# Attention on TensorE: the weighted sum of one pair and the transposes of the next exchanged in each slot

### What is the reference?

```python
x = x + L0(x)            # a 512x512 matrix per sequence, chosen by adapter id
# L1: 32 query heads, 8 key heads, D = 128, 512 cached keys and 32 new ones
q, k, v = x @ Wq.T, x @ Wk.T, x @ Wv.T        # q and k also RMS-normed and rotated
k_all = concatenate([k_cache[block_table], k])
v_all = concatenate([v_cache[block_table], v])
scores = where(valid, q @ k_all.T * SCALE, -1e30)
probs = softmax(scores)
x = x + (probs @ v_all) @ Wo.T
x = x + L2(x)            # a 32x32 matrix per sequence
x = x + L3(x)            # a 512x512 matrix with gated low-rank experts
```

### What does the change do?

The two last parts of TensorE's slot change places; all instructions and all waits stay as they are, each with its part. The prologue and the epilogue of the stage call the same function, so they change with it.

```diff
             def slot(t, n, do_scores, do_turn, do_values):
                 p = TP * t + n
                 if do_scores:
                     scores(t, n)
+                if do_values:
+                    values(p - 3, (n - 3) % TP, 2 * t + (n - 3) // (2 * HK) + 1)
                 if do_turn:
                     turn_probs(p - 2, n - 2)
-                if do_values:
-                    values(p - 3, (n - 3) % TP, 2 * t + (n - 3) // (2 * HK) + 1)
```

### What did one profiled run look like?

The page is one execution under the profiler, slowest core; times in us unless marked ns, Lnnn a source line. Parts: engine busy times, 40 slices in busy tenths (PEclk is TensorE's granted clock), DMA queues, the critical chain, the costliest instruction groups (busy, mean ns, idle before and its releaser), DMA issues.

```text
span 1349.0 us, 27955 instructions
## 1 busy us (share of the span) xinstructions
PE 1234.5 (92%) x8104; PEld 1077.2 (80%) x8104; DVE 964.5 (71%) x2000; ACT 835.3 (62%) x1758; POOL 685.6 (51%) x661
## 2 busy tenths in 40 slices
PE   2889998899999999989999999999898989699998
PEld 0567786688779999989898998989898988588873
DVE  6367886688518988989898988889898952233362
ACT  2156687688638777777777777777777752222310
POOL 0246788788404666767576766667576720000000
PEclk9889999999999999999999999999999999799999
DMA  8999658754443868686877878677868764655101
GB/s 344 412 341 324 247 174 253 251 172 147 138 136 112 278 223 281 228 281 222 283 239 252 270 237 278 218 264 237 290 202 279 250 193 164 194 146 154 34 1 62
DMA packets 205693, 297.13 MB, mean 220 GB/s; under 512 B 17444, under 2 KB 165284, under 8 KB 197540
## 3 DMA queue, kind: packets, MB, share of 16 engines
q1 hardware_dynamic: 186306, 228.27, 50.9%
q0 software_dynamic: 18432, 67.12, 14.4%
q10 hardware_dynamic: 866, 0.79, 0.2%
HBM read 249.98 MB, written 46.14 MB: 220 GB/s over the span
## 4 chain that ended last, share of the span: by engine, by line
PE 36%; POOL 26%; issue 20%; DMA 5%; SPq 4%; DVE 4%; ACT 3%; POOLq 1%; DVEq 0%; ACTq 0%
PE proj_ps L811 15%; POOL probs L586 14%; PE acc L923 10%; POOL vt L540 9%; DMA vt<-vcache,v_now 3%; PE acc L960 2%; PE l_ps L799 2%; PE o_ps L895 2%; PE turn_ps L821 2%; POOL v_now L535 1%; PE s_ps L871 1%; SPq L360 1%; SPq L517 1%; DMA o_raw<-o_scratch 1%; PE pt_ps L881 1%
## 5 line engine op out<-in xcount | busy, mean ns | idle before, releaser
L586 POOL TENSOR_TENSOR probs<-probs,inverse 128x544 f32<-128x544 f32 x256 | 280.5, 1096 | 269.2 <-DVE inverse L1141 264.3
L895 PE MATMUL o_ps<-probs_t,vt 128*128 128x128 f32 x2560 | 333.2, 278 | 44.3 <-DMA vt<-vcache,v_now 43.5
L895 PEld LDWEIGHTS o_ps<-probs_t,vt 128*128 128x128 f32 x2560 | 308.9, 193 | 51.0 <-issue 25.6
L1122 DVE TENSOR_TENSOR k_lo<-kt,k_hi 128x544 fp32r<-128x544 f32 x256 | 339.5, 1326 | 1.5 <-ACT k_hi L690 1.5
L733 ACT ACTIVATE probs_t<-pt_ps 128x640 f32<-128x640 f32 x256 | 180.4, 705 | 162.3 <-PE pt_ps L881 162.1
L741 ACT ACTIVATE probs<-probs,low 128x544 f32<-128x544 f32 x256 | 189.5, 740 | 0.3 <-DVE low L1144 0.3
L1144 DVE CUSTOM_DVE_ANT_0 probs<-s_ps,mask 128x544 f32<-128x544 f32 x256 | 180.8, 706 | 9.1 <-PE s_ps L871 9.1
L881 PE MATMUL pt_ps<-const,probs 128*128 128x128 f32 x1280 | 183.8, 275 | 0.1
L811 PE MATMUL proj_ps<-w_hi,x1t_hi 128*128 128x512 f32 x384 | 163.0, 425 | 13.4 <-DVE x1t_lo L1051 9.8
L540 POOL DMA_INDIRECT vt<-vcache,v_now x128 | 164.2, 1283 | 20.5 <-issue 7.8
L871 PE MATMUL s_ps<-k_hi,q_hi 128*128 128x288 f32 (+1 forms) x512 | 169.3, 331 | 3.5 <-DVE low L1144 3.1
(11 more groups left out here) (103 smaller groups left out, 2020.3 us busy)
## 6 DMA issues: line engine op xcount, KB each, us to landing
kt<-kcache SPq DMA_DIRECT2D x512, 128.0 KB, 4.2
w_sb<-w SPq DMA_DIRECT2D x33, 1024.0 KB, 10.9
w_raw<-wqkv SPq DMA_DIRECT2D x22, 1024.0 KB, 6.0
qk_scratch<-staged SPq DMA_DIRECT2D x80, 256.0 KB, 3.1
q_raw<-qk_scratch SPq DMA_DIRECT2D x32, 512.0 KB, 4.8
o_scratch<-o_sb SPq DMA_DIRECT2D x31, 512.0 KB, 4.5
o_raw<-o_scratch SPq DMA_DIRECT2D x7, 2048.0 KB, 12.0
wo_raw<-wo SPq DMA_DIRECT2D x8, 1024.0 KB, 5.1
```

The lines of the kernel that those rows point to most:

```text
L586: pool.tensor_tensor(probs[:, r, 0:KEYS], probs[:, r, 0:KEYS], inverse[:, r:r + 1].to_broadcast([P, KEYS]), ALU.mult)\
L895: last = pe.matmul(o_ps[n % 2][:, 0:P], vt[:, c, j, hk * D:(hk + 1) * D], probs_t[:, n % 2, j * P:(j + 1) * P], start=(j == 0), stop=(j == ...
L1122: dve.tensor_tensor(k_lo[:, r].rearrange("d (a b) -> d a b", b=PSIZE), kt[:, c, :, hk * PSIZE:(hk + 1) * PSIZE], k_hi[:, r].bitcast(F32).r ...
```

### What were the times without the change?

| | |
|---|---|
| median of 3 runs | 1349.25 us (1340.32 to 1356.73) |
| profiled execution, its span | 1349.0 us |
| TensorE busy (PE) | 1234.5 us, 92% |
| TensorE weight loads (PEld) | 1077.2 us, 80% |
| VectorE busy (DVE) | 964.5 us, 71% |
| ScalarE busy (ACT) | 835.3 us, 62% |
| GpSimd busy (POOL) | 685.6 us, 51% |
| moved by DMA | 297.13 MB, mean 220 GB/s |

### What happened to the run time?

New time over old: 1.0716, so slower.

The changed kernel takes 1441.8 us (median of 4 runs, 1438.48 to 1450.09) against 1347.19 us before (median of 4 runs, 1340.32 to 1356.73): a ratio of 1.0716, 95% interval 1.0671 to 1.0762. It is slower by about 95 us. The profiled execution has a span of 1448.3 us, 99.3 us more than the 1349.0 us before, at the same granted TensorE clock (0.976 and 0.977 of full speed).

A forecast was written before the change was run, and what follows sets the result against it. TensorE was taken to set the attention stage's pace, with slots slowing from 2.63 to 3.02 us: 1349 + 100 for slots - 20 for gathers = 1429 us. Predicted 1428 us, 1402 to 1456 us in 8 of 10 cases.

The forecast's parts named there:

- the moved dependence, from the copy to the weighted sum: TensorE's weighted sum waits for ScalarE's copy, starting 1.65 us behind the transposes: 2.98 us a slot, 90 us over 256 slots.
- a second loop through the exponential: Late copy in ScalarE's queue delays exp, `low`, scores and weighted sum: 5.86 us for two slots, 2.93 each.
- The term that was off in both: TensorE's weighted sum, taken as 1.33 us in the direct wait and in the loop through exp.
- the slot before takes 2.63 us throughout: TensorE's attention slot before the change: scores 0.76, transposes 0.54, weighted sum 1.33, without a gap, 2.63 us.
- splitting q adds about 0.5 us where it falls: In two slots of eight the split of q, about 0.5 us, makes the exp loop bind; 3.02 us a slot taken.
- slower slots would shorten the wait for the gathers: TensorE's waits for the gathers of vt: slower slots give them more time, crediting 20 of 35.8 us.
- The way out that was named: ScalarE's copy hides behind the scores, TensorE stays gapless at 2.63 us, about 1345 us; chance within 1% 0.05.

### Why was the prediction right, and which of its steps were wrong?

The main cause, shown: the exchange put the weighted sum of pair p-3 (1.11 us on TensorE) into a loop of dependences two slots long. The loop is: the transposes of a pair; ScalarE's copy of them, at the head of its slot; the split of k and the exponential behind it in the same queue; `inverse` and `low` on VectorE, whose slot waits for that exponential before it takes `low`; the scores, which need `low` as there is one `s_ps`; the weighted sum; the transposes. It takes 5.64 us for two slots in the changed kernel, 2.82 us each, where TensorE's own work is 2.42 us. Without the weighted sum it would take 5.64 - 1.11 = 4.53 us, 2.27 a slot, and hide behind TensorE. The exchange made a second, shorter loop as well: the transposes, the copy, the weighted sum that waits for it, the next transposes, 2.72 us a slot, which is also more than 2.42.

With the copy moved behind the exponential, which opens the longer loop, the changed kernel fell from 1441.8 to 1373.3 us; over the whole stage the seven slots of eight without the gathers' wait went from 647.0 to 608.6 us (559.4 before the change), all at the 2.72 to 2.74 us of the shorter loop, and the slot with that wait gave the rest. With the weighted sum taken one pair later, which opens the direct wait for the copy, those seven stayed at 640.5 us, and only the gathers' wait went (1391.5 us in all). With both edits it took 1287.9 us, and its slots, by the pair's place in its sequence of eight, were back at means of 2.39 to 2.63 us.

A copy at the head of ScalarE's slot can delay an exponential that doesn't use it because the exponential comes behind it: in the changed kernel ScalarE idled 260.0 us ahead of the copies (162.1 before). The Trainium skill, "PSUM — Partial Sum Buffer", section "Engine vs sequencer instructions", says that the queues of ScalarE, VectorE and GpSimd are strict first-in-first-out. The trace agrees: in one slot of the changed kernel the copy starts at 814.16 us, the split of k at 814.77 and the exponential at 815.31, in the order of the program.

Point by point:

- That the change is slower, by about 80 us (1428 us, range 1402 to 1456): right. Measured 1441.8 us, 95 us more than the 1347.2 us beside it.
- That the moved dependence, from the copy to the weighted sum, is what costs, with a second loop through the exponential "about as long": both loops are real. Their ranks were wrong. The direct wait was put first with 2.98 us a slot, the loop through the exponential second with 2.93. Measured they are 2.72 us (alone in the kernel with the copy last) and 2.82 us. The longer one paces the stage.
- The term that was off in both is the weighted sum, taken as 1.33 us from its weights to the next ones. It is 1.11 us; with it the two sums come to 2.76 and 2.82 us, in the measured order. The 1.33 was read off a slot that was called gapless and wasn't: there `low` ended at 806.65 us and the scores' weights came at 806.76, so VectorE, behind a split of q, had set that slot. In a slot of the kernel before that TensorE sets, `low` had ended at 816.41 us, 0.19 us ahead of the scores' weights. It shows the 1.11 us, from 815.49 to 816.60, and 2.41 us from transposes to transposes (timeline of the kernel before):

```profile
814.96 0.56 PEld L881 LDWEIGHTS pt_ps<-const,probs 128*128 128x128 f32 x5
...
815.49 1.20 PEld L895 LDWEIGHTS o_ps<-probs_t,vt 128*128 128x128 f32 x10
...
816.33 0.08 DVE L1144 DVE_READ_ACCUMULATOR2_ANT low<- 128x1 f32 x1
...
816.60 0.19 PEld L871 LDWEIGHTS s_ps<-k_hi,q_hi 128*128 128x128 f32 x1
...
817.37 0.57 PEld L881 LDWEIGHTS pt_ps<-const,probs 128*128 128x128 f32 x5
```

- That the slot before takes 2.63 us throughout: wrong. By the pair's place in its sequence of eight, the mean slot is 2.40 to 2.49 us in four of the seven places without the gathers' wait and 2.56 to 2.65 in the other three. The start was too high by 0.12 us in the mean (559.4 us over 223 slots is 2.51 us) and the end too high by as much (3.02 us forecast; 647.0 us over as many slots is 2.90), so the difference, 0.39 us forecast and 0.39 us measured, came out right by luck, through two errors that cancel.
- That splitting q adds about 0.5 us where it falls: right in size, 3.44 us against 2.92 in the usual long slot, but it shows in one slot of eight, where two were expected.
- That slower slots would shorten the wait for the gathers, by 20 of 35.8 us: wrong. Against 35.8 us before, 32.2 us are left; by the slots, 57 us (134.3 us in the 32 slots that hold the wait, less 32 x 2.42) became 51 (what issuing the gathers a slot earlier removed). The 14 to 16 us too much that this step credited are as much as the 14 us by which the forecast fell short. Two things nearly cancelled. With slower slots, 2.76 us passed from the end of the last gather's issue to the transposes of the sequence's first pair, where it was 1.17. But the exchange also brought the first weighted sum of a sequence nearer to those transposes: 1.61 us behind their first weights (0.85 + 0.76), where it was a slot and the next transposes, 2.42 + 0.54 = 2.96 (the prediction had 2.63 there, without the next transposes, and no term rested on it). So the weighted sum is due 4.37 us behind the issue, where it was due after 4.13, and it started only after 6.1 us in the mean, where it was 5.8.
- The way out that was named, a copy early enough to hide behind the scores, didn't come about: even with ScalarE free the weighted sum starts 1.61 us behind the transposes' weights, and TensorE's other work there is 0.55 + 0.76 = 1.31 us, so it stands idle for 0.3 us.

### What carries over to other kernels?

When the order of a software pipeline is changed, write down each loop of dependences that comes back to the same instruction a few slots later, with its length divided by its slots; the longest sets the pace, and a part moved between two others adds its time to every loop that runs across them, also to loops that never use its result. A copy that heads an in-order queue lengthens every step behind it; place it behind the work that others wait for, and give a consumer a whole slot between it and its producer. With both done the new order was 4.4% faster than the old one without them, most of which was the gathers' wait; whether the old order gains as much from them is not shown. Before a row's spacing is taken as an engine's own time, look whether another engine's row ends just ahead of the next one.

### What did the runs show of the hardware?

VectorE's subtraction for the low part of k (128x544) takes longer the later a GpSimd normalization that overlaps it ends. In the kernel before, 60 of the 256 took 1.60 to 1.75 us; they began within 0.09 us of GpSimd's normalization. Nearly all of the others began 0.37 to 0.48 us behind it and took 1.19 to 1.30 us. One that overlapped no normalization took 0.72 us. The next rows are from the timeline of the kernel before: that one, then one that starts 0.33 us behind GpSimd, one that starts with it, and one 0.47 us behind it:

```profile
400.45 0.72 DVE L1122 TENSOR_TENSOR k_lo<-kt,k_hi 128x544 fp32r<-128x544 f32 x1
...
441.79 1.10 POOL L586 TENSOR_TENSOR probs<-probs,inverse 128x544 f32<-128x544 f32 x1
...
442.12 1.37 DVE L1122 TENSOR_TENSOR k_lo<-kt,k_hi 128x544 fp32r<-128x544 f32 x1
...
813.75 1.75 DVE L1122 TENSOR_TENSOR k_lo<-kt,k_hi 128x544 fp32r<-128x544 f32 x1
813.81 1.10 POOL L586 TENSOR_TENSOR probs<-probs,inverse 128x544 f32<-128x544 f32 x1
...
815.86 1.09 POOL L586 TENSOR_TENSOR probs<-probs,inverse 128x544 f32<-128x544 f32 x1 [0.94 <-DVE inverse L1141]
...
816.33 1.20 DVE L1122 TENSOR_TENSOR k_lo<-kt,k_hi 128x544 fp32r<-128x544 f32 x1
```

The ends follow one number: 443.49 - 442.89 = 0.60, 815.50 - 814.91 = 0.59 and 817.53 - 816.95 = 0.58 us behind the end of GpSimd's instruction. All 253 subtractions of this trace that overlap a normalization end 0.57 to 0.61 us behind it, also those that began first; in the changed kernel it is 0.57 to 0.60 us. GpSimd's instruction takes 1.09 to 1.10 us in each of the three. The subtraction goes on as if it got most of its 0.72 us only once GpSimd was done. That is read from the traces; no run was made to move the two apart.

The Trainium skill, "SBUF — State Buffer", section "Who interferes with whom", says that a VectorE instruction with two SBUF inputs contends with a GpSimd instruction that reads SBUF. The trace agrees: 1.75 us for the pair that starts together, 1.20 us for the pair 0.47 us apart, 0.72 us alone. In the changed kernel nearly all subtractions start 0.37 to 0.48 us behind GpSimd (mean 1206 ns, 1326 before). The exchange took about 31 us of VectorE's time away with it (339.5 to 308.8 us busy), and the kernel was slower all the same, as VectorE had become one that waits.
